# Four graph layers on one chip: diagonal blocks of a mask in one VectorE instruction, and new orders of the engines' work

## The edit

The mask of graph 1 gets a flat buffer of four times 640 columns, in which the four diagonal blocks of 128x128 lie at one constant step; so one VectorE instruction multiplies them all by `not_self`. The lists of TensorE, ScalarE and VectorE are in another order; GpSimd and SyncE have one pair of pieces exchanged or one moved each. The amount of matrix work is the same. `x.0@0`, the load of graph 0's `x`, is now SyncE's first piece.

```diff
@@ buffers @@
-        barred = [sb(f"barred{g}", [P, TILES, NODES], BF16) for g in range(GRAPHS)]
+        diagonal_step = NODES + P
+        barred_flat = [sb(f"barred{g}", [P, TILES * diagonal_step], BF16) for g in range(GRAPHS)]
+        barred = [b[:, 0:TILES * NODES].rearrange("p (t m) -> p t m", m=NODES) for b in barred_flat]
+        barred_diagonals = [b[:, :].rearrange("p (t m) -> p t m", m=diagonal_step)[:, :, 0:P] for b in barred_flat]
...
@@ VectorE, next_graph @@
                 if what == "barred" and n == 2:
                     dve.wait_ge(allow, 2)
-                    for t in range(TILES):
-                        d = barred[g][:, t, t * P:(t + 1) * P]
-                        last = nc.vector.tensor_tensor(d, d, not_self[:, :], ALU.mult)
-                    last.then_inc(allow, 1)
+                    nc.vector.tensor_tensor(barred_diagonals[g], barred_diagonals[g],
+                                            not_self[:, :].unsqueeze(1).to_broadcast([P, TILES, P]),
+                                            ALU.mult).then_inc(allow, 1)
...
@@ PE_PROGRAM, its start @@
-    attn.S.0@0 attn.S.1@0 attn.S.2@0 attn.S.3@0 attn.S.4@0 attn.S.5@0 next.proj.2@0 attn.S.6@0 next.proj.0@1
-    attn.S.7@0 next.proj.1@1 attn.M.0@0 attn.S.8@0 attn.T.0@0 next.spread.0@1 attn.S.9@0 attn.T.1@0 attn.S.10@0
-    next.spread.1@1 attn.T.2@0 attn.S.11@0 next.spread.2@1 attn.T.3@0 attn.S.12@0 attn.V.0@0 attn.S.13@0 attn.T.4@0
+    attn.S.0@0 attn.S.1@0 attn.S.2@0 next.proj.2@0 attn.S.3@0 attn.S.4@0 attn.S.5@0 attn.S.6@0 next.proj.0@1
+    attn.S.7@0 next.proj.1@1 attn.M.0@0 attn.S.8@0 attn.T.0@0 attn.T.1@0 next.spread.0@1 attn.S.9@0 next.spread.1@1
+    attn.S.10@0 attn.T.2@0 attn.S.11@0 next.spread.2@1 attn.T.3@0 attn.S.12@0 attn.V.0@0 attn.T.4@0 attn.S.13@0
...
@@ PE_PROGRAM, where graph 0 is in its relations @@
-    mid.ff2.0@1 mid.ff2.1@1 mid.ff1.2@1 mid.ff1.3@1 late.agg.2@0 mid.ff2.2@1 mid.ff2.3@1 late.agg.3@0 late.aggb.2@0
-    late.aggb.3@0 late.rel.0@0 late.rel.1@0 late.rel.2@0 late.rel.3@0 mid.turn_y1.0@1 mid.turn_y1.1@1
-    mid.gat_right.0@1 late.turn_y3.0@0 mid.gat_right.1@1 late.turn_y3.1@0 late.near1.0@0 late.root.0@0 mid.gat_h.1@1
+    mid.ff2.0@1 mid.ff2.1@1 mid.ff1.2@1 mid.ff1.3@1 late.rel.0@0 mid.ff2.2@1 mid.ff2.3@1 late.agg.2@0 late.agg.3@0
+    late.aggb.2@0 late.aggb.3@0 late.rel.1@0 late.rel.2@0 mid.turn_y1.0@1 late.rel.3@0 mid.turn_y1.1@1
+    mid.gat_right.1@1 mid.gat_right.0@1 late.turn_y3.0@0 late.turn_y3.1@0 late.near1b.0@0 late.near1.0@0
...
@@ DVE_PROGRAM, its start @@
-    next.bmax.0@0 next.blt.0@0 next.bdiag.0@0 attn.S.0@0 attn.S.1@0 next.bmax.1@0 next.blt.1@0 attn.S.2@0
...
-    attn.S.14@0 attn.S.15@0 next.allowed.0@0 next.proj.0@1 next.proj.1@1 attn.S.16@0 attn.S.17@0 attn.S.18@0
+    next.bmax.0@0 next.blt.0@0 next.bdiag.0@0 attn.S.0@0 next.bmax.1@0 attn.S.1@0 next.blt.1@0 attn.S.2@0
...
+    attn.S.14@0 attn.S.15@0 next.proj.0@1 next.proj.1@1 attn.S.16@0 next.allowed.0@0 attn.S.17@0 attn.S.18@0
...
@@ POOL_PROGRAM @@
-    attn.mask.0@1 mid.x.0@1 mid.x1.0@0 mid.x1.1@0 attn.mask.2@1 attn.mask.4@1 attn.mask.6@1 mid.x1.0@1 mid.y2.0@0
+    mid.x.0@1 attn.mask.0@1 mid.x1.0@0 mid.x1.1@0 attn.mask.2@1 attn.mask.4@1 attn.mask.6@1 mid.x1.0@1 mid.y2.0@0
@@ SP_PROGRAM @@
-    next.xT.0@1 prep.weights.0@0 attn.x.0@0 attn.x.0@1 late.store.0@0 late.store.1@0 late.store.0@1 late.store.1@1
+    attn.x.0@0 next.xT.0@1 prep.weights.0@0 attn.x.0@1 late.store.0@0 late.store.1@0 late.store.0@1 late.store.1@1
```

More of the change, by code:

```diff
@@ L79 @@
+    attn.S.10@0 attn.T.2@0 attn.S.11@0 next.spread.2@1 attn.T.3@0 attn.S.12@0 attn.V.0@0 attn.T.4@0 attn.S.13@0
     next.spread.3@1 attn.T.5@0 attn.S.14@0 attn.V.1@0 attn.S.15@0 attn.T.6@0 attn.T.7@0 attn.M.1@0 next.proj.2@1
-    attn.T.8@0 attn.S.0@1 attn.V.2@0 attn.T.9@0 attn.S.1@1 prep.fold.0@0 attn.T.10@0 attn.S.2@1 attn.V.3@0 attn.T.11@0
+    attn.T.8@0 attn.S.0@1 attn.V.2@0 attn.S.1@1 attn.T.9@0 prep.fold.0@0 attn.T.10@0 attn.S.2@1 attn.V.3@0 attn.T.11@0
     attn.S.3@1 attn.T.12@0 attn.S.4@1 attn.T.13@0 attn.S.5@1 attn.V.4@0 attn.S.6@1 attn.T.14@0 attn.S.7@1 attn.V.5@0
-    attn.S.8@1 attn.T.15@0 attn.M.0@1 attn.V.6@0 attn.S.9@1 attn.T.0@1 attn.V.7@0 attn.S.10@1 attn.T.1@1
@@ L83 @@
[L83 to L87, removed]
@@ L88 @@
-    attn.T.15@1 mid.gat_h.1@0 attn.V.4@1 mid.gat_h.0@0 attn.V.5@1 attn.V.6@1 mid.gat_turn.0@0 attn.V.7@1
+    attn.S.8@1 attn.T.15@0 attn.M.0@1 attn.V.6@0 attn.V.7@0 attn.S.9@1 attn.T.0@1 mid.turn_ctx.0@0 attn.T.1@1
+    attn.S.10@1 mid.turn_ctx.1@0 mid.turn_back.0@0 attn.T.2@1 mid.turn_back.1@0 mid.wo.0@0 attn.S.11@1 attn.T.3@1
+    attn.T.4@1 mid.wo.1@0 attn.T.5@1 attn.S.12@1 attn.V.0@1 mid.turn_z.0@0 attn.S.13@1 attn.T.6@1 mid.ff1.0@0
+    mid.turn_z.1@0 attn.S.14@1 attn.S.15@1 mid.ff1.1@0 mid.ff1.2@0 mid.ff2.0@0 mid.ff1.3@0 mid.ff2.1@0 attn.M.1@1
@@ L89 @@
+    mid.ff2.2@0 mid.ff2.3@0 attn.T.7@1 attn.V.1@1 attn.T.8@1 attn.T.9@1 attn.V.2@1 attn.V.3@1 attn.T.10@1
+    mid.turn_y1.1@0 attn.T.11@1 attn.T.12@1 mid.turn_y1.0@0 attn.T.13@1 mid.gat_right.1@0 mid.gat_right.0@0
+    attn.T.14@1 attn.T.15@1 attn.V.4@1 mid.gat_h.0@0 attn.V.5@1 mid.gat_h.1@0 attn.V.6@1 attn.V.7@1 mid.gat_turn.0@0
     mid.gat_turn.1@0 mid.gat_sum.0@0 mid.gat_sum.1@0 mid.gat_turn.2@0 mid.gat_turn.3@0 mid.gat_sum.2@0
-    mid.turn_ctx.0@1 mid.turn_ctx.1@1 mid.gat_sum.3@0 mid.turn_back.0@1 late.agg.0@0 mid.wo.0@1 mid.turn_back.1@1
+    mid.turn_ctx.1@1 mid.turn_ctx.0@1 mid.gat_sum.3@0 mid.turn_back.0@1 late.agg.0@0 mid.wo.0@1 mid.turn_back.1@1
@@ L91 @@
     late.agg.1@0 mid.wo.1@1 mid.turn_z.0@1 late.aggb.0@0 mid.ff1.0@1 late.aggb.1@0 mid.ff1.1@1 mid.turn_z.1@1
-    mid.ff2.0@1 mid.ff2.1@1 mid.ff1.2@1 mid.ff1.3@1 late.agg.2@0 mid.ff2.2@1 mid.ff2.3@1 late.agg.3@0 late.aggb.2@0
-    late.aggb.3@0 late.rel.0@0 late.rel.1@0 late.rel.2@0 late.rel.3@0 mid.turn_y1.0@1 mid.turn_y1.1@1
-    mid.gat_right.0@1 late.turn_y3.0@0 mid.gat_right.1@1 late.turn_y3.1@0 late.near1.0@0 late.root.0@0 mid.gat_h.1@1
-    mid.gat_h.0@1 late.near1b.0@0 late.near1b.1@0 late.near1.1@0 mid.gat_turn.0@1 late.near_w.1@0 mid.gat_turn.1@1
@@ new lines @@
+    late.aggb.2@0 late.aggb.3@0 late.rel.1@0 late.rel.2@0 mid.turn_y1.0@1 late.rel.3@0 mid.turn_y1.1@1
+    mid.gat_right.1@1 mid.gat_right.0@1 late.turn_y3.0@0 late.turn_y3.1@0 late.near1b.0@0 late.near1.0@0
+    late.near1.1@0 late.near1b.1@0 late.root.0@0 mid.gat_h.0@1 late.near_w.0@0 mid.gat_h.1@1 late.near_w.1@0
+    mid.gat_turn.0@1 late.turn_h1.0@0 mid.gat_turn.1@1 mid.gat_sum.0@1 late.near2b.0@0 mid.gat_sum.1@1 late.near2.0@0
+    mid.gat_turn.2@1 mid.gat_turn.3@1 mid.gat_sum.2@1 late.turn_h1.1@0 late.near2.1@0 late.near2.2@0 mid.gat_sum.3@1
@@ new lines @@
+    late.near2.3@0 late.near2.4@0 late.near2b.1@0 late.near2b.2@0 late.near2.5@0 late.root.1@0 late.near_w.2@0
+    late.near2b.3@0 late.near2b.4@0 late.near2b.5@0 late.agg.0@1 late.near_w.3@0 late.agg.1@1 late.agg.2@1
+    late.aggb.0@1 late.aggb.1@1 late.rel.0@1 late.agg.3@1 late.aggb.2@1 late.rel.1@1 late.aggb.3@1 late.rel.2@1
+    late.rel.3@1 late.turn_y3.0@1 late.turn_y3.1@1 late.near1.0@1 late.near1b.0@1 late.near1.1@1 late.root.0@1
+    late.near1b.1@1 late.near_w.0@1 late.near_w.1@1 late.turn_h1.0@1 late.near2.0@1 late.turn_h1.1@1 late.near2b.0@1
@@ L105 @@
+    late.near2.1@1 late.near2b.1@1 late.near2b.2@1 late.near2.2@1 late.near2b.3@1 late.near2.3@1 late.near2.4@1
+    late.near2.5@1 late.root.1@1 late.near2b.4@1 late.near2b.5@1 late.near_w.2@1 late.near_w.3@1
 """)
@@ L107 @@
     next.proj.2@0 next.proj.0@1 next.proj.1@1 attn.M.0@0 attn.T.0@0 attn.T.1@0 next.spread.0@1 attn.T.2@0 attn.T.3@0
-    next.spread.1@1 attn.T.4@0 attn.T.5@0 attn.T.6@0 attn.T.7@0 next.spread.2@1 attn.T.8@0 attn.T.9@0 attn.T.10@0
-    attn.T.11@0 next.spread.3@1 attn.T.12@0 attn.T.13@0 attn.T.14@0 attn.M.1@0 attn.T.15@0 attn.T.16@0 next.proj.2@1
+    next.spread.1@1 attn.T.4@0 attn.T.5@0 next.spread.2@1 attn.T.6@0 attn.T.7@0 attn.T.8@0 attn.T.9@0 next.spread.3@1
+    attn.T.10@0 attn.T.11@0 attn.T.12@0 attn.T.13@0 attn.T.14@0 attn.M.1@0 attn.T.15@0 next.proj.2@1 attn.T.16@0
@@ L110 @@
     attn.T.17@0 attn.T.18@0 attn.T.19@0 prep.fold.0@0 attn.T.20@0 attn.T.21@0 attn.C.0@0 attn.T.22@0 attn.T.23@0
-    attn.T.24@0 attn.T.25@0 attn.T.26@0 attn.T.27@0 attn.T.28@0 attn.T.29@0 attn.T.30@0 attn.M.0@1 attn.T.31@0
-    attn.T.0@1 attn.T.1@1 attn.C.1@0 attn.T.2@1 attn.T.3@1 attn.T.4@1 mid.back.0@0 attn.T.5@1 attn.T.6@1 attn.T.7@1
-    mid.back.1@0 attn.T.8@1 mid.rstd.0@0 attn.T.9@1 attn.T.10@1 attn.T.11@1 mid.z.0@0 mid.rstd.1@0 attn.T.12@1
+    attn.T.24@0 attn.T.25@0 attn.T.26@0 attn.T.27@0 attn.T.28@0 attn.T.29@0 attn.T.30@0 attn.T.31@0 attn.M.0@1
@@ L114 @@
+    attn.C.1@0 attn.T.0@1 attn.T.1@1 attn.T.2@1 attn.T.3@1 mid.back.0@0 attn.T.4@1 attn.T.5@1 mid.back.1@0 attn.T.6@1
+    attn.T.7@1 attn.T.8@1 mid.rstd.0@0 attn.T.9@1 attn.T.10@1 attn.T.11@1 mid.rstd.1@0 mid.z.0@0 attn.T.12@1
     attn.T.13@1 mid.ff1.0@0 mid.z.1@0 mid.ff1.1@0 mid.ff1.2@0 mid.ff1.3@0 attn.M.1@1 mid.rstd.2@0 attn.T.14@1
```

(42 more changed lines are left out.)

17 lines of the change are left out of this document (added).

## The computation

```python
# 0: transformer block, 8 heads of 16; allowed = adj or its transpose or the diagonal
allowed = (adj > 0) | (swapaxes(adj, 1, 2) > 0) | eye
scores = where(allowed, (q / 4) @ k.T, -inf);  ctx = softmax(scores) @ v
x0 = ln(x + ctx @ Wo.T + bo);  y = ln(x0 + relu(x0 @ W1.T + b1) @ W2.T + b2)
# 1: graph attention
e = leaky_relu(el[:, :, None] + er[:, None, :], 0.2);  e = where(adj > 0, e, -9e15);  y = softmax(e) @ h
# 2: relations 1..4
y = sum_r (adj == r) @ x @ weight[r] + bias
# 3: two convolutions over the edges with code 1
h = elu(x @ w_root + b + ((adj == 1).T @ x / degree) @ w_rel)
```

## The kernel as it stood

| | before |
|---|---|
| time, median of 3 runs | 186.32 us (185.48 to 187.12) |
| profiled execution, own time | 185.32 us |
| its span, slowest core (5) | 183.5 us |
| spans of the 8 cores | 182.4 to 183.5 us |
| mean granted TensorE clock of the cores | 0.941 to 0.965 |
| TensorE busy | 161.8 us, 88% |
| VectorE busy | 144.1 us, 79% |
| ScalarE busy | 115.0 us, 63% |
| GpSimd busy | 74.9 us, 41% |

### Profiler output for the unedited kernel

How to read it: one execution, slowest core, us unless ns; L and a number is a source line. 1 busy time by engine, 2 the same in 40 slices (tenths; PEclk the granted TensorE clock), 3 DMA queues, 4 the chain that set the end, 5 groups by cost and what they waited for, 6 DMA issues and landing times. The chain is left out here.

```text
span 183.5 us, 3126 instructions; the slowest of 8 cores (182.4 to 183.5 us)
## 1 busy us (share of the span) xinstructions
PE 161.8 (88%) x1004; PEld 99.5 (54%) x1004; DVE 144.1 (79%) x461; ACT 115.0 (63%) x269; POOL 74.9 (41%) x88
## 2 busy tenths in 40 slices
PE   7875998889999999999699997999589999979750
...
DVE  4279979869999889989859798668888879355674
ACT  2262117977783778847699855776879964434732
POOL 5596003997999897783672002800000002000000
PEclk9998559999999999999999999999969999999996
DMA  6891939600000000000000000000000000100001
...
DMA packets 2464, 5.99 MB, mean 33 GB/s; under 512 B 400, under 2 KB 912, under 8 KB 2192
## 3 DMA queue, kind: packets, MB, share of 16 engines
...
## 5 line engine op out<-in xcount | busy, mean ns | idle before, releaser
L1406 POOL TENSOR_TENSOR probs<-probs,allowed 128x512 f32<-128x512 f32 x40 | 47.2, 1214 | 21.6 <-ACT probs L931 21.0
L1132 DVE CUSTOM_DVE_ANT_0 ring<-ring,barred 128x512 f32<-128x512 f32 x42 | 28.7, 713 | 3.6 <-PE ring L639 3.3
L931 ACT ACTIVATE probs<-ring 128x512 f32<-128x512 f32 x37 | 20.7, 600 | 8.1 <-PE ring L672 5.5
L1132 DVE CUSTOM_DVE_ANT_0 B_bank<-B_bank,barred 128x512 f32<-128x512 f32 x22 | 15.2, 711 | 3.3 <-PE ring L639 1.7
L931 ACT ACTIVATE probs<-B_bank 128x512 f32<-128x512 f32 x27 | 15.5, 602 | 3.4 <-PE B_bank L672 1.8
L639 PE MATMUL ring<-k_pack,q_pack 64*128 64x512 f32 x42 | 15.2, 496 | 2.6 <-DVE maxima L1132 1.9
L687 PE MATMUL C_bank<-probs,values 128*32 128x512 f32 x128 | 16.6, 603 | 0.7 <-POOL probs L1406 0.7
L1431 POOL TENSOR_TENSOR skip<-state,rows 128x512 f32<-128x512 f32 x2 | 3.0, 1500 | 32.5 <-DVE state L1159 32.5
L1159 DVE TENSOR_SCALAR state<-state,moments,rstd 128x128 f32<-128x128 f32 x40 | 13.7, 388 | 1.8 <-ACT rstd L1032 1.5
L1029 ACT ACTIVATE log_var<-moments,eps_tile 128x2 f32<-128x2 f32 x24 | 7.0, 292 | 10.0 <-DVE moments L1148 9.9
L662 PE MATMUL ring<-q_pack,k_pack 64*128 64x512 f32 x37 | 12.4, 452 | 0.2 <-DVE maxima L1132 0.2
...
## 6 DMA issues: line engine op xcount, KB each, us to landing
...
```

Source lines behind the costliest of these rows:

```text
L931: nc.scalar.activation(probs[slot % 4][:, j, :], bank_of(g, "T", n), ACT.Exp, scale=SCALE).then_inc(exped, 1)
L1132: nc.vector.tensor_tensor_reduce(out=bank, in0=bank, in1=barred[g][:, t, :], scale=1.0, scalar=-3e38, op0=ALU.add, op1=ALU.max, accum_out= ...
L1406: nc.gpsimd.tensor_tensor(probs[n % 4][:, j, :], probs[n % 4][:, j, :], allowed[:, n % TILES, :], ALU.mult).then_inc(masked, 1)
```

## A guess before measuring

TensorE was taken to bound most of the program (88% busy), VectorE the opening. 1.2 + 0.7 + 0.2 - 0.3 = 1.8, plus 0.3 for the shorter stop, gave about 2.1 us: 184.2 us, range 181.5 to 187.3.

## Timing with the edit

New time over old: 0.994, so faster.

| | before | after |
|---|---|---|
| time, median of 20 runs | 186.07 us (184.80 to 187.49) | 185.06 us (184.07 to 191.46) |
| ratio to before, 95% interval | | 0.994 (0.9916 to 0.9964) |
| span of the slowest core in the profile | 183.5 us (core 5) | 182.6 us (core 3) |
| spans of the 8 cores | 182.4 to 183.5 us | 181.1 to 182.6 us |
| mean granted clock of the cores | 0.941 to 0.965 | 0.964 to 0.975 |

A forecast was written before the change was run, and what follows sets the result against it.

The forecast's parts named there:

- The opening: Start of the program: values projection fills TensorE's stop, VectorE's waits go (1.2 us), low parts earlier (0.7), stop shorter (0.3).
- a lead of its stream is carried: From 30 to 110 us: TensorE is nearly always busy, so its lead persists, except where GpSimd's masks can't follow.
- the earlier low parts: Opening: `allowed` (0.69 us) moves back, so low parts that the second graph's packing waits for come 0.7 us earlier.
- The diagonals: Graph 1's mask: four diagonal products, 0.88 us, become one of perhaps 0.4; TensorE has other work, so at most 0.2 gained.
- The later orders: Orders behind the opening: counted as zero, because the normalisation chain between the fourth relation and y3 remains.
- one chain near the end: Between the fourth relation and y3: the normalisation chain, said to remain, so the later orders count as zero.
- The load of x: Start of the program: x's load moves where DMA engines are already 0.85 busy; counted as 0.3 us lost.
- The way to the other side: x delays codes and x_turned, clock falls, fourth relation product behind a y1 transpose starts a stop: about 188.5 us; slower by over 1%: 0.15.

## Looking back

### Why the prediction was right in direction and wrong in its reasons

It said 184.2 us with a range from 181.5 to 187.3; measured were 185.06. So the direction and the range held, and half of the 2.1 us forecast came. Of the chances the largest, 0.47, went to faster by over 1%; it was 0.6% (0.36 to 0.84). The sum behind it was wrong in nearly every term, and that its total lay near is luck.

**The main cause.** The gain is that of two parts that the prediction gave nothing or next to nothing. The single instruction for the four diagonal blocks alone made the kernel 0.68% faster (ratio 0.9932, 0.9900 to 0.9963; 1.3 us). The new order of the second half of the middle (graph 1's later attention beside graph 0's graph attention), where the two transposes of y1 were put apart, made it 0.47% faster alone (0.9953, 0.9924 to 0.9982; 0.9 us). The late orders (graph 1's `mid` and both graphs' last two layers) give a good half of it back: the changed kernel with only these put back took 0.9877 of the time before, against 0.994 with them, so they cost 0.6%. The product of the parts measured alone (these three, the opening orders, and the early load of x), 0.9932 x 0.9953 x 1.0035 x 0.9997 x 1.0015 = 0.993, agrees with the whole.

**The opening, counted as 1.2 + 0.7 + 0.3 us: the mechanism came, the gain didn't.** The prediction said that the values projection, moved up into TensorE's stop, would take half as long, shorten the stop from 1.63 us to 0.4 to 0.6, and keep the clock up. In the changed kernel it took 1.16 us instead of 2.07, and the stop was 0.25 us. But the 1.63 us was the row of one core: by core the stop was 0.77 to 1.67 us. TensorE only met the pace of VectorE later, stopped for 0.90 us at 20.4 us, and the clock fell there: the time at the lower level between 12 and 30 us shrank from 10.2 to 6.8 us in the mean of cores and didn't vanish. With this one piece moved and nothing else, the copy of graph 0's first row maxima came 0.85 us earlier, and the kernel took 1.0004 (0.9973 to 1.0036) of the time before. With all opening orders, the later place of `allowed` among them, it took 0.9997 (0.9958 to 1.0037). The failed step is "a lead of its stream is carried". With the one piece moved the 0.85 us of lead had become 0.15 by the copy of graph 0's first context, and between the two, on 7 of 8 cores, VectorE ran into GpSimd at the diagonals. That isn't the whole of it. The span from first to last instruction, in the mean of all cores and runs, was 0.5 us shorter with the piece alone (182.0 against 182.5 us), and no shorter with all opening orders (182.5), although in the profile of those only 1 of 8 cores had a long diagonal product. So the other new orders of the opening, counted as 0.7 us gained by the earlier low parts, gave nothing and seem to have taken these 0.5 us back. Where they do it is open. Whether the opening would pay with the diagonals already in one instruction wasn't tried by itself.

**The diagonals, counted as at most 0.2 us: the size, six times too small.** The step was to take the row of one core, four times 0.22 us, for that of all, and to price the change by VectorE's own time. Even there the four overlap and took 0.63 us, not 0.88, so the own time saved is 0.2 us. But on 3 of the 8 cores of the kernel before one of the four took 1.19 us: it came 0.1 us behind the start of a GpSimd product, and ended just behind its end. That put 1.0 us on the core's path (5.9 to 6.0 us instead of 5.0 from the diagonals to the copy of graph 0's first context), in front of the scores of graph 1 that TensorE waited for. The time of the kernel is that of its slowest core, so a delay that strikes some cores counts more than in the mean: with the one instruction the time fell by 1.3 us, the mean span of all cores by 0.8 (181.9 against 182.7 us). That GpSimd holds VectorE there is read from the traces. Over 56 cores with four instructions GpSimd started ahead of the fourth on 23, and exactly these had the long product. With one instruction it started as early on 9 of 32 cores and held none. Moving GpSimd's product away instead wasn't tried.

**The later orders, counted as zero.** The prediction looked at one chain near the end, found it unchanged, and let that stand for some four fifths of the lists. At 89 us the trace before already had a stop of 1.34 us of TensorE ahead of the y1 transposes, released by VectorE's normalisation, in a stretch where TensorE is otherwise full. Apart and with score work between the transposes wait for nothing, which gave 0.8 us of the 1.34. On some cores the clock had also fallen behind the stop (0.69 in the five microseconds behind it), for 1.5 us more: on 12 of 56 cores with the old order, on none of 32 with the new one. The chain that ended last in the kernel before, followed back on its slowest core, goes back to this stop (90.37 us) and no further. The two transposes alone weren't moved, so what the other pieces of that stretch add isn't shown.

**The load of x, counted as 0.3 us lost.** Moved to the front alone it gave 1.0015 (0.9981 to 1.0049), which neither shows the loss nor excludes it; the mean span of the cores was 0.5 us longer (183.2 against 182.7 us), so the sign was right. In the changed kernel the DMA share in the window from 5 to 7.5 us was 0.98, where it had been 0.85.

**The way to the other side** named the late orders. They do cost 0.6%, but not by the step it gave. The fourth relation product, now behind a y1 transpose, found no new stop. TensorE stops where h1 is transposed earlier, waiting 0.8 us for VectorE's ELU.
